# Top-k attention group: TensorE's depthwise products split around the value products, exponentials ahead of the second count, and the product with the rank mask on GpSimd

## The chip, the cores and the metric

One core of a Trainium2 chip runs the whole program. The metric is the device time of one execution in microseconds. The engines are TensorE (PE in the profile, with PEld for its weight loads), VectorE (DVE), ScalarE (ACT), GpSimd (POOL) and SyncE (SP). Each works through a queue of its own in order; they meet through semaphores.

## The reference

The program is a chain of four convolution blocks on an input of 8 x 64 x 32 x 32 numbers. The change lies in the first block, in a sparse attention with 8 heads of 8 channels over the 256 tokens of the low band of a wavelet split. Cut to that part:

```python
q = _l2norm(q); k = _l2norm(k)
attn = jnp.clip(jnp.einsum('bhnd,bhmd->bhnm', q, k) * scale, -32.0, 32.0)
_, idx = jax.lax.top_k(attn, k_num)              # k_num = 128 of 256
attn = jnp.where(mask_of(idx), attn, -1e9)
attn = jax.nn.softmax(attn, axis=-1)
out = jnp.einsum('bhnm,bhmd->bhnd', attn, v)
...
y = depthwise_conv3x3(high, dw_w)                # 192 channels, beside the attention
```

For each row of 256 scores the 128 largest are kept, and a softmax over them weighs the values. The depthwise 3 x 3 convolution of the three high bands doesn't depend on the attention.

## The kernel before

The function `top_k` handles 32 groups (`GROUPS`). A group is four tiles of 128 rows by 256 scores. The rows' 128th largest score is found like this: ScalarE counts by a sign with a running sum how many scores lie above a threshold, VectorE improves the threshold, and after two such rounds and a last count the threshold lies a few ranks off. VectorE then takes the 16 largest scores under the threshold (two rounds of eight), and picks the one of the right rank with a mask `hot`.

The engines work on neighbouring groups at once. In the round of group g:

- VectorE runs `select(g)`: L844 masks the scores into WK, then the first eight (`best8`, L833), striking them out (L839), the mask `hot` (L853), `aim(g + 1)` (L814, L816), which waits for the first count of the next group, the second eight, the product `picked` (L861), its sum `kth` (L863), `settle(g + 1)` (L822, L826), which waits for the second count, and four instructions for EP (L872), the exponentials of the kept scores. `aim` and `settle` write the threshold that the next count needs.
- ScalarE runs the first count of group g + 1 (`count_start`, L740), the copy of the transposed weights of g - 1 (`weights`, L773), the second count (`count_aim`, L748), the exponentials of g + 1 (L766), the last count (`count_last`, L758), the copy of sums (L779) and sometimes a copy of a depthwise bank (L786).
- TensorE runs the scores of group g + 1 (L673), which overwrite the bank of group g - 1 and so wait until EP of g - 1 is written (`chosen`), the transposes of EP of g - 1 (`turn`, L686), the products with the values (L700), which wait for ScalarE's copy, and its share of the depthwise products (L711): 6 units (3 bands x 2 banks) of 9 taps, 54 products, two to a group, in groups 0 to 26. A unit begins when ScalarE has copied the unit before it out of the one bank they share. One product has two records in the trace.
- GpSimd makes 27 diagonal matrices for the depthwise products at the start (L612), clears a tile (L614), and then makes one product for each group (`after`, L618), which is read after the last group; VectorE waits for it (`checked`) two groups later, before it writes `best` again.

Group 0's counts and exponentials are issued ahead of the loop, in an order of their own.

Of the kernel before, what the change touches and what calls it, by code (L numbers as in the profile page):

```python
# [193 lines left out]
def program(nc, A, C, out):  # L194
# [3 lines left out]
    with outer:  # L198
# [350 lines left out]
        def top_k(st, sb, sem):  # L549
# [29 lines left out]
            SUMSj = SUMS[:, :, :, :, :].rearrange("p (b a j) c n d -> p b a (j c) (n d)", b=NB, a=2)  # L579
            slots = K["slots"][:, :].rearrange("p (u s) -> p u s", u=4)  # L580
            pieces = [(s, k, tap) for s in range(3) for k in range(2) for tap in range(TAPS)]
            SHARE = 2

            def unit(t, g, u):

# [16 lines left out]
                return t.rearrange("p u n -> p (u n)")  # L602

            def piece_of(g):
                return pieces[SHARE * g:SHARE * g + SHARE]

            with nc.Block() as blk:
                @blk.gpsimd
                def _(g):
                    for s in range(3):  # L610
                        for tap in range(TAPS):
                            g.tensor_scalar(DIAG[:, s, tap, :], K["ident"][:, :], HE[:, s, tap:tap + 1], None, ALU.mult)  # L612
                        g.drain().then_inc(diag, 1)
                    g.memset(zero[:, :], 0.0)  # L614
                    g.drain().then_inc(zeroed, 1)
                    for n in range(GROUPS):
                        g.wait_ge(ranked, n + 1)
                        g.tensor_tensor(after[:, n, :, :], hot[:, n % 2, :, :], best[:, n % 2, :, 1:CAND + 1],  # L618
                                        ALU.mult).then_inc(checked, 1)

# [41 lines left out]
                @blk.tensor  # L662
                def _(t):
                    def scores(g):
                        b, hh = g // 8, g % 8
                        tok = slice(b * NTOK, b * NTOK + NTOK)
                        if g >= 2:
                            t.wait_ge(chosen, g - 1)
                        for nt in range(2):
                            for par in range(2):  # L670
                                r = 64 * par + 32 * (hh // 4)
                                o = b * NTOK + 128 * nt
                                mm = t.matmul(PS[:, 2 * (g % 2) + par, NTOK * nt:NTOK * nt + NTOK],  # L673
                                              QM[r:r + 32, hh % 4, o:o + 128], qk_all[r:r + 32, 1, tok],
                                              start=True, stop=True)
                        mm.then_inc(s_ps, 1)

                    def turn(g):

                        t.wait_ge(chosen, g + 1)  # L680
                        if g:
                            t.wait_ge(pt_sb, g)
                        for u in range(4):
                            for mt in range(2):
                                c = 256 * (u % 2) + 128 * mt
                                mm = t.transpose(PS[:, 4 + u // 2, c:c + 128], EP[:, g % 2, u, 128 * mt:128 * mt + 128],  # L686
                                                 K["ident"][:, :])
                        mm.then_inc(turned, 1)

                    def values(g):  # L690
                        b, hh = g // 8, g % 8
                        t.wait_ge(pt_sb, g + 1)
                        if g:
                            t.wait_ge(o_sb, g)
                        for par in range(2):
                            for nt in range(2):
                                u = 2 * par + nt
                                for mt in range(2):
                                    c = ((b * 16 + hh + 8 * par) * 2 + mt) * D1
                                    mm = t.matmul(PS[:, 6, D1 * u:D1 * u + D1], PT[:, u, 128 * mt:128 * mt + 128],  # L700
                                                  VTf[:, c:c + D1], start=(mt == 0), stop=(mt == 1))
                        mm.then_inc(o_ps, 1)

                    def depthwise(g):

                        for s, k, tap in piece_of(g):
                            if tap == 0:
                                t.wait_ge(diag, s + 1)
                                if s or k:
                                    t.wait_ge(dw_sb, 2 * s + k)  # L710
                            mm = t.matmul(PS[:, 7, :], DIAG[:, s, tap, :],  # L711
                                          HI[:, s, 2 * k:2 * k + 2, tap // 3:tap // 3 + HW2, tap % 3:tap % 3 + HW2],
                                          start=(tap == 0), stop=(tap == TAPS - 1))
                            if tap == TAPS - 1:
                                mm.then_inc(dw_ps, 1)

                    t.wait_ge(queried, 1)
                    scores(0)
                    for g in range(GROUPS):
                        if g + 1 < GROUPS:  # L720
                            t.wait_ge(queried, min(g + 2, 4))
                            scores(g + 1)
                        if g:
                            turn(g - 1)
                            values(g - 1)
                        depthwise(g)
                    turn(GROUPS - 1)
                    values(GROUPS - 1)
                    t.wait_ge(redo_in, 1)
                    t.matmul(PS[:, 4, 0:1], ones[:, :], n_missed[:, :], start=True, stop=True).then_inc(redo_ps, 1)  # L730

                @blk.scalar
                def _(a):
# [59 lines left out]
                    for g in range(GROUPS):  # L793
                        if g + 1 < GROUPS:
                            count_start(g + 1)
                        if g:
                            weights(g - 1)
                        if g + 1 < GROUPS:
                            count_aim(g + 1)
                            exponentials(g + 1)  # L800
                            count_last(g + 1)
                        if g:
                            sums(g - 1)
                        take_depthwise(g)
# [5 lines left out]
                def _(v):  # L810
# [31 lines left out]
                    def select(g):  # L842
                        v.wait_ge(signed, g + 1)
                        v.scalar_tensor_tensor(out=WK[:, :, :], in0=sign[:, g % 2], scalar=TAKEN, in1=scored(g),  # L844
                                               op0=ALU.mult, op1=ALU.min)
                        v.tensor_scalar(need[:, :], over[:, g % 2], -0.5, None, ALU.mult)
                        if g >= 2:
                            v.wait_ge(checked, g - 1)
                        v.tensor_scalar(best[:, g % 2, :, 0], nthr[:, g % 2], -1.0, None, ALU.mult)
                        v.drain().then_inc(cut, 1)  # L850
                        best8(g, 0)
                        strike(g, 0)
                        v.tensor_tensor(hot[:, g % 2], slots, need[:, :].unsqueeze(2).broadcast_to([128, 4, CAND]),  # L853
                                        ALU.is_equal)
                        if g + 1 < GROUPS:
                            aim(g + 1)
                        else:
                            v.drain()
                        best8(g, 1)
                        v.sem_inc(ranked, 1)  # L860
                        v.tensor_tensor(picked[:, :, :], hot[:, g % 2], best[:, g % 2, :, 0:CAND], ALU.mult)  # L861
                        v.drain()
                        v.tensor_reduce(kth[:, g, :], picked[:, :, :], AX.X, ALU.add)  # L863
                        if g + 1 < GROUPS:
                            settle(g + 1)
                        else:
                            v.drain()
                        v.wait_ge(e_sb, g + 1)
                        if g >= 2:
                            v.wait_ge(turned, g - 1)  # L870
                        for u in range(4):
                            v.scalar_tensor_tensor(out=EP[:, g % 2, u, :], in0=scored(g)[:, u, :],  # L872
                                                   scalar=kth[:, g, u:u + 1], in1=E[:, g % 2, u, :],
                                                   op0=ALU.is_ge, op1=ALU.mult)
                        v.drain().then_inc(chosen, 1)
# [6 lines left out]
                    for g in range(GROUPS):  # L882
                        select(g)
                    v.memset(ones[:, :], 1.0)
                    v.wait_ge(checked, GROUPS)
                    v.tensor_reduce(later[:, :], after[:, :, :, :].rearrange("p g u s -> p (g u) s"), AX.X, ALU.add)
                    v.drain()
                    v.tensor_tensor(missed[:, :], later[:, :], kth[:, :, :].rearrange("p g u -> p (g u)"), ALU.is_ge)
# [1460 lines left out]
```

## Time and profile before

| | us |
|---|---|
| median of 3 runs | 3963.75 (3952.57 to 3967.2) |
| the profiled execution | 3959.45 |
| its span, first to last instruction | 3957.7 |
| VectorE busy over the span | 3075.9 (78%) |
| ScalarE busy | 2901.6 (73%) |
| TensorE busy | 3311.5 (84%) |
| GpSimd busy | 909.0 (23%) |

The span holds all four blocks; the top-k groups lie between about 100 and 460 us. Times in rows are microseconds from the span's start, and the mean of one instruction is in ns. A row of the timeline gives start, length, engine, line, operation, output and input, and in brackets how long the engine stood idle before it and what ended that. The windows' columns are the length, the busy time of PE, PEld, DVE, ACT and POOL with their instructions, the granted TensorE clock as a share of 2.4 GHz, the DMA share and GB/s.

### The profile page before, as it was taken

How to read it: one execution, taken by the hardware profiler on the slowest of the kernel's cores; microseconds unless marked ns; L12 is line 12 of the kernel's file. 1: busy time of each engine (PE TensorE's matmuls, PEld its weight loads, DVE VectorE, ACT ScalarE, POOL GpSimd, SP SyncE). 2: the span in 40 equal slices, each digit the busy share in tenths (PEclk: the TensorE clock that was granted, in tenths of full speed). 3: DMA queues.
4: the chain of work that ended last, by engine and by line, in shares of the span. 5: the costliest groups of instructions: out<-in, count | busy, mean ns of one | idle time of the engine just before them, and what ended most of it. 6: DMA issues, size and time to landing. Idle time of an engine off the chain costs nothing. (4 is left out here: it accounts for less than half of the span.)

```text
span 3957.7 us, 58571 instructions
## 1 busy us (share of the span) xinstructions
PE 3311.5 (84%) x22186; PEld 1315.6 (33%) x22186; DVE 3075.9 (78%) x3332; ACT 2901.6 (73%) x2954; POOL 909.0 (23%) x974
## 2 busy tenths in 40 slices
PE   3788648999999999899999999997686787786666
PEld 2455414233333333332333334433232232232212
DVE  5777666999999999579999999993376666666555
ACT  1767523999999999479999999991356665656655
POOL 1100000000000000000000000000577777777775
PEclk7666578999999999999999999998798897898677
DMA  2200000000000000000000000000213123123211
GB/s 47 103 1 1 1 0 4 1 2 2 1 1 1 2 2 1 1 1 2 1 1 1 1 2 1 2 1 16 55 53 74 53 58 74 53 62 70 58 53 43
DMA packets 117620, 89.55 MB, mean 23 GB/s; under 512 B 96496, under 2 KB 98576, under 8 KB 117340
## 3 DMA queue, kind: packets, MB, share of 16 engines
q0 software_dynamic: 28672, 58.78, 5.3%
q1 hardware_dynamic: 87036, 26.30, 3.0%
q8 instruction: 197, 3.23, 0.3%
q10 hardware_dynamic: 1632, 0.56, 0.1%
q14 instruction: 83, 0.68, 0.1%
HBM read 65.60 MB, written 19.96 MB: 22 GB/s over the span
## 5 line engine op out<-in xcount | busy, mean ns | idle before, releaser
L1579 ACT ACTIVATE adder_layer_Z<-adder_layer_CP,AN 128x2048 f32 x984 | 1873.3, 2005 | 31.4 <-PE PS L1540 30.5
L1540 PE MATMUL PS<-adder_layer_Z,c_adder_out 128*32 128x512 f32 x16896 | 1843.2, 593 | 57.6 <-ACT adder_layer_Z L1579 32.5
L1625 DVE TENSOR_SCALAR adder_layer_Z<-adder_layer_CP,AW 128x2048 f32 x1128 | 1369.7, 1281 | 44.8 <-PE PS L1540 30.7
L1540 PEld LDWEIGHTS PS<-adder_layer_Z,c_adder_out 128*32 128x32 f32 x16896 | 645.4, 110 | 1255.1 <-issue 1180.8
L1996 POOL DMA_INDIRECT sampler_G<-neighbours,sampler_IDX x896 | 853.4, 952 | 373.7 <-issue 272.9
L2283 ACT ACTIVATE sampler_HY<-PS,G_hat 128x512 f32<-128x512 f32 x512 | 308.9, 685 | 266.3 <-PE PS L2162 205.4
L1632 DVE SCALAR_TENSOR_TENSOR adder_layer_Z<-adder_layer_CP,AW,adder_layer_Z 128x1024 f32<-128x1024 f32 x384 | 476.4, 1282 | 33.5 <-issue 33.5
L2055 DVE TENSOR_TENSOR sampler_G<-sampler_G,PS 128x1792 f32<-128x1792 f32 x64 | 129.4, 2021 | 157.9 <-DMA sampler_G<-neighbours,sampler_IDX 152.7
L2285 ACT ACTIVATE sampler_HY<-sampler_HY 128x2048 f32<-128x2048 f32 x128 | 244.5, 1910 | 9.0 <-issue 0.4
L1497 POOL MEMSET XP<- 128x4624 f32 x1 | 4.0, 3952 | 1044.2 <-PE PS L1556 1044.2
L1492 POOL MEMSET adder_layer_CP<- 128x4624 f32 x2 | 7.9, 3954 | 1020.0 <-POOLq L1487 1019.8
L2086 DVE TENSOR_TENSOR P<-sampler_HY,PS 128x2048 f32<-128x2048 f32 x64 | 146.4, 2287 | 99.3 <-PE PS L2218 92.7
L2059 DVE TENSOR_REDUCE sampler_VAL<-sampler_G 128x448 f32<-128x1792 f32 x64 | 208.5, 3258 | 5.1
L2171 PE MATMUL PS<-sampler_HXM,G_spread 32*128 32x512 f32 x128 | 86.7, 763 | 134.1 <-DVEq L2088 133.5
L2179 PE MATMUL PS<-c_ident,sampler_VAL 128*128 128x128 f32 (+1 forms) x256 | 56.0, 357 | 151.0 <-DVEq L2061 150.9
L2086 DVE TENSOR_TENSOR RAW<-sampler_HY,PS 128x2048 f32<-128x2048 f32 x64 | 146.4, 2287 | 18.3 <-issue 10.0
L700 PE MATMUL PS<-VT,top_k_PT 128*128 128x9 f32 x512 | 100.0, 334 | 56.5 <-ACT top_k_PT L773 56.5
L1767 PE MATMUL PS<-XP,WB 128*128 128x512 f32 x288 | 136.3, 630 | 11.5 <-ACT sampler_HT L1822 8.5
L700 PEld LDWEIGHTS PS<-VT,top_k_PT 128*128 128x128 f32 x512 | 97.0, 291 | 66.5 <-ACT top_k_PT L773 66.5
L740 ACT ACTIVATE top_k_junk<-PS,START 128x256 f32<-128x256 f32 x128 | 59.0, 473 | 80.6 <-PE PS L673 80.5
L2179 PEld LDWEIGHTS PS<-c_ident,sampler_VAL 128*128 128x128 f32 (+1 forms) x256 | 33.4, 168 | 227.5 <-DVEq L2061 216.4
L2262 ACT ACTIVATE sampler_VT<-PS 128x384 f32<-128x384 f32 x64 | 30.8, 482 | 97.5 <-PE PS L2179 97.5
(380 smaller groups left out, 2862.6 us busy)
## 6 DMA issues: line engine op xcount, KB each, us to landing
sampler_G<-neighbours,sampler_IDX POOLq DMA_INDIRECT x896
neighbours<-top_k_zero SPq DMA_DIRECT2D x16, 578.0 KB, 7.0
neighbours<-sampler_HT SPq DMA_DIRECT2D x256, 32.0 KB, 1.7
X<-in_x SPq DMA_DIRECT2D x8, 256.0 KB, 6.2
out<-X SPq DMA_DIRECT2D x8, 256.0 KB, 3.1
P<-in_L_conv_conv_w SPq DMA_DIRECT2D x4, 144.0 KB
P<-in_L_conv_add_w SPq DMA_DIRECT2D x4, 144.0 KB
RAW<-in_L_conv_w SPq DMA_DIRECT2D x4, 144.0 KB
```

What stands on the lines that cost most here:

```text
L700: mm = t.matmul(PS[:, 6, D1 * u:D1 * u + D1], PT[:, u, 128 * mt:128 * mt + 128], VTf[:, c:c + D1], start=(mt == 0), stop=(mt == 1))
L1540: mm = t.matmul(PS[32 * j:32 * j + 32, k, :], K["adder_out"][:, 32 * i:32 * i + 32], Z[:, r % SLOTS, j, c:c + BANK], start=False, stop=Fal ...
L1579: op = a.activation(z(r, j), seen(ch, ty, tx), ACT.Relu, bias=ANf[:, weight(ty, tx, j, i)])
L1625: op = v.tensor_scalar(z(r, j), seen(ch, ty, taps[0]), AWf[:, weight(ty, taps[0], j, i)], 0.0, ALU.subtract, ALU.max)
L1632: op = v.scalar_tensor_tensor(out=z(r, j)[:, b], in0=seen(ch, ty, tx)[:, b], scalar=AWf[:, weight(ty, tx, j, i)], in1=z(r, j)[:, b], op0=A ...
L1767: mm = t.matmul(pre(k), w[:, tap, :], src[:, y:y + 16, x:x + W], start=(tap == 0), stop=(last and tap == TAPS - 1))
L1996: g.indirect_dma_start(G[th % RING][:, k, :], None, tables[b], bass.IndirectOffsetOnAxis(ap=IDX[:, b % 2, step, k:k + 1], axis=0))\
L2055: v.tensor_tensor(g3, g3, WP.unsqueeze(2).broadcast_to([128, GK * 4, CG]), ALU.mult)
L2059: v.tensor_reduce(VAL[:, th % 2, :, :], gt[:, :, :].rearrange("p k (q c) -> p k c q", q=4), AX.X, ALU.add)
L2086: v.tensor_tensor(M[part][:, :, :], HY[:, part], HXB.unsqueeze(1).broadcast_to([128, HATS, BANK]), ALU.mult)
L2283: a.activation(HY[:, part, j, :], PYB, ACT.Abs, bias=GR["hat"][:, c:c + 1])
L2285: a.activation(HY[:, part].rearrange("p c f -> p (c f)"), HY[:, part].rearrange("p c f -> p (c f)"), ACT.Relu, scale=-1.0, bias=1.0)\
```

## The change

Four edits in `top_k`. The depthwise products of a unit are dealt over five groups (2, 2, 2, 2, 1), so that they reach to group 29, and of the two of a group the first is issued between the transposes and the products with the values, the second behind them. ScalarE issues the exponentials of group g + 1 before its second count instead of behind it. GpSimd makes `picked` as well as `after`, and `checked` counts two for a group. VectorE issues `settle` directly behind the second eight, and then waits for GpSimd's `picked` before the sum `kth`, which now lies between `settle` and EP.

```diff
-            SHARE = 2
+            SPAN = 5
             def piece_of(g):
-                return pieces[SHARE * g:SHARE * g + SHARE]
+                first = TAPS * (g // SPAN)
+                return pieces[first + 2 * (g % SPAN):min(first + 2 * (g % SPAN) + 2, first + TAPS)]
...
                         g.wait_ge(ranked, n + 1)
+                        g.tensor_tensor(picked[:, :, :], hot[:, n % 2], best[:, n % 2, :, 0:CAND],
+                                        ALU.mult).then_inc(checked, 1)
                         g.tensor_tensor(after[:, n, :, :], hot[:, n % 2, :, :], best[:, n % 2, :, 1:CAND + 1],
                                         ALU.mult).then_inc(checked, 1)
...
-                    def depthwise(g):
+                    def depthwise(g, part):
-                        for s, k, tap in piece_of(g):
+                        for s, k, tap in piece_of(g)[part:part + 1]:
...
                             turn(g - 1)
+                        depthwise(g, 0)
+                        if g:
                             values(g - 1)
-                        depthwise(g)
+                        depthwise(g, 1)
...
                         if g + 1 < GROUPS:
+                            exponentials(g + 1)
                             count_aim(g + 1)
-                            exponentials(g + 1)
                             count_last(g + 1)
...
                         if g >= 2:
-                            v.wait_ge(checked, g - 1)
+                            v.wait_ge(checked, 2 * g - 2)
...
                         v.sem_inc(ranked, 1)
-                        v.tensor_tensor(picked[:, :, :], hot[:, g % 2], best[:, g % 2, :, 0:CAND], ALU.mult)
-                        v.drain()
-                        v.tensor_reduce(kth[:, g, :], picked[:, :, :], AX.X, ALU.add)
                         if g + 1 < GROUPS:
                             settle(g + 1)
-                        else:
-                            v.drain()
+                        v.wait_ge(checked, 2 * g + 1)
+                        v.tensor_reduce(kth[:, g, :], picked[:, :, :], AX.X, ALU.add)
+                        v.drain()
...
-                    v.wait_ge(checked, GROUPS)
+                    v.wait_ge(checked, 2 * GROUPS)
```

## Rows read from the trace of the kernel before

**Rows 1.** Waits, 100 to 470 us: engine, line, releaser; total, times, longest.
```profile
DVE top_k_nthr L814 <- ACTq L742: 19.5, 15, 2.8
```

**Rows 2.** Windows: the top-k steps, the last four, and 5 us after rows 5.
```profile
100.70:443.60 342.90, 271.76 (x1066) 180.88 (x1067) 273.08 (x930) 246.44 (x840) 17.03 (x43) 0.63 0.09 30
...
403.20:443.60 40.40, 29.41 (x131) 24.85 (x131) 34.95 (x120) 32.26 (x109) 1.24 (x4) 0.54 0.00 1
...
385.00:390.00 5.00, 3.69 (x18) 3.28 (x16) 3.30 (x12) 4.74 (x15) 0.31 (x1) 0.50 0.00 0
395.00:400.00 5.00, 2.81 (x26) 2.39 (x22) 3.79 (x16) 4.54 (x16) 0.31 (x1) 1.00 0.01 3
```

**Rows 3.** Timeline, VectorE in a quick group, and one L844 of another.
```profile
301.46 1.22 DVE L844 SCALAR_TENSOR_TENSOR top_k_WK<-top_k_sign,PS 128x1024 f32<-128x1024 f32 x1 [0.69 <-ACTq L760]
...
306.16 0.15 DVE L814 TENSOR_TENSOR top_k_nthr<-top_k_above,SLOPE 128x4 f32<-128x4 f32 x1
...
308.20 0.38 DVE L861 TENSOR_TENSOR top_k_picked<-top_k_hot,top_k_best 128x64 f32<-128x64 f32 x1
...
308.66 0.22 DVE L863 TENSOR_REDUCE top_k_kth<-top_k_picked 128x4 f32<-128x64 f32 x1
308.80 0.15 DVE L822 SCALAR_TENSOR_TENSOR top_k_above<-top_k_above,SLOPE 128x4 f32<-128x4 f32 x1
...
309.40 1.66 DVE L872 SCALAR_TENSOR_TENSOR top_k_EP<-PS,top_k_kth,top_k_E 128x256 f32<-128x256 f32 x4 [0.20 <-issue]
...
311.56 1.22 DVE L844 SCALAR_TENSOR_TENSOR top_k_WK<-top_k_sign,PS 128x1024 f32<-128x1024 f32 x1 [0.51 <-ACTq L760]
...
198.71 1.22 DVE L844 SCALAR_TENSOR_TENSOR top_k_WK<-top_k_sign,PS 128x1024 f32<-128x1024 f32 x1 [0.20 <-ACTq L760]
```

**Rows 4.** Timeline, TensorE's scores and ScalarE in the quick group.
```profile
302.04 1.13 PE L673 MATMUL PS<-qk,top_k_QM 32*128 32x256 f32 x8
...
306.62 0.47 ACT L748 ACTIVATE top_k_junk<-PS,top_k_nthr 128x256 f32<-128x256 f32 x1 [0.29 <-DVEq L817]
...
308.66 1.02 ACT L766 ACTIVATE top_k_E<-PS 128x1024 f32<-128x1024 f32 x1
...
309.58 0.47 ACT L758 ACTIVATE top_k_sign<-PS,top_k_nthr 128x256 f32<-128x256 f32 x1
```

**Rows 5.** Timeline, TensorE in a slow group.
```profile
381.63 2.08 PE L673 MATMUL PS<-qk,top_k_QM 32*128 32x256 f32 x8
383.64 1.97 PE L686 MATMUL PS<-c_ident,top_k_EP 128*128 128x128 f32 x8
386.93 3.59 PE L700 MATMUL PS<-VT,top_k_PT 128*128 128x9 f32 x16 [1.31 <-ACT top_k_PT L773]
390.36 3.76 PE L711 MATMUL PS<-HI,XP 128*128 128x512 f32 x4
394.05 1.20 PE L673 MATMUL PS<-qk,top_k_QM 32*128 32x256 f32 x8
```

**Rows 6.** Timeline, ScalarE and VectorE in the slow group.
```profile
383.76 0.47 ACT L740 ACTIVATE top_k_junk<-PS,START 128x256 f32<-128x256 f32 x1 [4.23 <-PE PS L673]
...
386.77 0.47 ACT L748 ACTIVATE top_k_junk<-PS,top_k_nthr 128x256 f32<-128x256 f32 x1
...
388.75 0.17 DVE L822 SCALAR_TENSOR_TENSOR top_k_above<-top_k_above,SLOPE 128x4 f32<-128x4 f32 x1 [0.28 <-ACTq L750]
...
391.70 1.22 DVE L844 SCALAR_TENSOR_TENSOR top_k_WK<-top_k_sign,PS 128x1024 f32<-128x1024 f32 x1 [0.69 <-ACTq L760]
```

**Rows 7.** Timeline, GpSimd at the start and around group 0.
```profile
89.03 7.30 POOL L612 TENSOR_SCALAR XP<-c_ident,HE 128x128 f32<-128x128 f32 x9 [83.92 <-POOLq L250]
...
96.44 3.78 PE L711 MATMUL PS<-HI,XP 128*128 128x512 f32 x4 [2.88 <-POOLq L613]
...
107.52 0.23 DVE L861 TENSOR_TENSOR top_k_picked<-top_k_hot,top_k_best 128x64 f32<-128x64 f32 x1
108.67 0.31 POOL L618 TENSOR_TENSOR top_k_after<-top_k_hot,top_k_best 128x64 f32<-128x64 f32 x1 [0.18 <-issue]
```

## The prediction

> **What bounds the kernel now.** I first read the total of one wait and the windows of the top-k stretch. The 32 groups' marks L844 start 31 equal steps from end to end of the stretch of [rows 2]: 342.90 us, 11.06 us a step, under a twelfth of the span of 3957.7. Nothing else is edited, so no more than a few per cent of the time is at stake. VectorE is busy 273.08 of the 342.90 us and stands 19.5 us in front of L814, the aim, for a count by ScalarE [rows 1, 2].
>
> Then the timeline of one quick group [rows 3, 4]. VectorE goes from L844 at 301.46 to the next at 311.56: a step of 10.10 us. Its marks: aim (L814) 4.70 after L844; settle (L822) 2.64 after the aim; EP (L872) 0.60 after settle; next L844 2.16 after EP. The end of this step hangs on ScalarE: the second count starts 0.46 after the aim, the exponentials stand behind it, and only behind them (0.92 later) the last count at 309.58, although settle had its numbers by about 309.2. L844 waits 0.51 for that count.
>
> Then a slow group on TensorE [rows 5]: scores to scores 394.05 - 381.63 = 12.42 us, made of scores 2.01, turn 1.97, a wait of 1.32 for ScalarE's copy, values 3.43 and two depthwise products 3.69. There TensorE's queue is the step: the scores come right behind the depthwise products, the first count waits 4.23 us for them, and from that count's start it is 391.70 - 383.76 = 7.94 us to the next L844 [rows 6]. The granted clock was 0.50 (1.2 GHz) there, and 1.00 (2.4 GHz) in the stretch after the two products in one run [rows 2, 5]. At 2.4 GHz the scores take 1.13 instead of 2.08 [rows 4, 5]. So the mean of 11.06 is a mixture of 10.10 (VectorE with ScalarE) and 11.5 to 13 (TensorE at half clock).
>
> **The change part by part.**
>
> *Product on GpSimd.* VectorE loses L861: 0.46 us from its start to the reduction's [rows 3]. GpSimd gains 32 products like the one it has, 0.31 each [rows 7]. Its answer comes in time if it is there when settle is over: product behind the second best-eight, at the time at which L861 starts now (aim + 2.04), + 0.31, + the hand-over. No row shows VectorE waiting for GpSimd; the nearest is TensorE released by GpSimd's nine diagonals, which end at 89.03 + 7.30 = 96.33 and release at 96.44: 0.11 [rows 7]. That gives aim + 2.46, and the answer is wanted at about aim + 2.9. It costs nothing while a cover of about 0.45 us holds; beyond it, each us late costs one us a group. What it can collide with: L861 took 0.38 beside GpSimd's product and 0.23 in group 0, where GpSimd was not running it [rows 3, 7]. GpSimd's second product will now run beside settle, so 0 to 0.15 a group; I take 0.05.
> In group 0 the new product queues behind the diagonals and the memset, to 108.67 [rows 7]; with 0.31 and 0.11 its reduction starts at 109.1 instead of about 107.8. Once, about +1 us.
>
> *Settle ahead of the reduction, exponentials ahead of the second count.* Settle now starts when the second count is read: 388.75 - 386.77 = 1.98 behind that count's start [rows 6], that is aim + 0.46 + 1.98 = aim + 2.44 instead of 2.64. The last count no longer has the exponentials in front, so ScalarE ends early (0.45 behind settle + 1.98 = settle + 2.43). On VectorE the reduction now lies between settle and EP: its 0.22 and a drain of 0.08 (from L861's end to the reduction's start) make 0.30 [rows 3]. EP at settle + 0.90, 1.66 long, then at least the 0.20 that stands before an L844 which waits for nothing longer [rows 3]: settle + 2.76. The VectorE step is 4.70 + 2.44 + 2.76 = **9.90**, with the collision 9.95 (bounds 9.90 to 10.05).
> But the exponentials are now queued in front of the second count. The second count, with the copy ahead of it, starts 386.77 - 383.76 = 3.01 behind the first count's start [rows 6]; the exponentials put their 309.58 - 308.66 = 0.92 [rows 4] between: 3.93. They are hidden only while the first count starts by L844 + 1.23.
>
> *Depthwise products split.* One product (3.69 / 2 = 1.85 at half clock) goes into the wait between turn and values, 1.32 long there [rows 5]; the other stays behind the values. The scores then wait for EP instead of TensorE's queue. EP's drain ends about when L844 starts. At full clock the scores end 1.13 later and the count starts 0.05 behind them, L844 + 1.18: inside the limit, so 9.95 holds. At half clock it starts 2.13 later (383.76 - 381.63); the second count at 2.13 + 3.93 = L844 + 6.06, settle + 1.98, L844 + 2.76: a step of **10.80**. And where TensorE stays at half clock throughout with two products, its queue is 2.01 + 1.97 + 1.85 + 3.43 + 1.85 = **11.11**; the copy is there in time, since values could start 5.30 behind the scores [rows 5] and turn and product take 5.83. The last group of each five has one product, so 10.80 at half clock. The two or three steps without depthwise, now 10.10 (40.40 us for four, at a clock of 0.54 [rows 2]), become 10.80 at half clock. In the kernel before, three units begin on the second product of a pair and wait for ScalarE's copy; with five groups to a unit none does. It is in the mean that I start from.
>
> **Which clock.** This decides between the three steps and cannot be read off. In the rows the clock is up behind two depthwise products in one run [rows 2, 5], and it lies near half where there are none [rows 2]. After the change no two stand together, but one stands right behind the turn, and TensorE has fewer gaps while it is the bound. I take a mixture, as before: of 31 steps 13 at 9.95, 10 at 10.80, 8 at 11.11: 129.4 + 108.0 + 88.9 = 326.3, with group 0 327.3. Against 342.9 that is **-15.6 us**. The profiled execution goes from 3959.45 to about 3944; the median of the runs shown is 3963.75, 4.3 above it, so I say **3948**.
>
> The Trainium skill, TensorE: Matmul & The Clock Gate, "Part 4: PE-mode transpose", says that a transpose does not count as TensorE activity and that the full clock does not come on for it. By that, the product behind the turn gains no help from it, and the clock would stay down. The granted clock near half in the groups of scores, turn and values alone agrees [rows 2], but no row shows a turn with a product behind it.
>
> **The rivals.** *The clock stays at half.* For it: no run of two products is left, and the last four steps at 0.54. Against it: turn and product together are as long an unbroken stretch as the pair was. All 31 steps: 24 at 11.11 and 7 at 10.80, 342.2, with group 0 343.2: +0.3, **3964**, no change. Chance 0.25. This is where the sentence of the Trainium skill above leads.
>
> *The clock stays up.* 29 steps at 9.90, two without depthwise at 10.80, 308.7, with group 0 309.7: -33.2, **3930.5**. For it: TensorE's work is more evenly spread. Against it: at full clock a group leaves TensorE idle for over 2 us in front of the scores. Chance 0.15.
>
> *Slower: a product that starts alone shows its load of weights.* Place: TensorE's queue at half clock, where the products now stand behind the turn and behind the values. Sixteen values products with their sixteen loads take 3.43, 0.21 a load [rows 5]; four such loads laid open a group (two records to a product) make the queue 11.11 + 0.86 = 11.97, and 24 x 0.86 gives +21: **3985**. It decides from 11.95 a step. Against it: the pair's second product loads its weights within the same 3.69. Chance 0.06.
>
> *GpSimd's answer comes late.* With 1 us more than 0.42 from ranking to answer, 0.55 of it shows at 31 steps, +17, and the gain is gone: **3965**. The 0.11 speaks against. Chance 0.04; under a third of this goes above +0.5%.
>
> The mixture holds 0.50, with its own range of -8 to -24: 3940 to 3956.
>
> **The numbers.** One execution to the next of this kernel differs by up to 0.4%, so 0.5% (20 us) is about what can be told from no change. Faster by more: the clock that stays up, 0.15, and under a third of the mixture (more than about 17 steps at 9.95), 0.15: 0.30. Slower by more: 0.06 and 0.01: 0.07. Within: 0.63. The range leaves out half of the full-clock case and the slower ends: 3930 to 3967.
>
> **What would show it.** Right: L814's idle for the first count falls from 19.5 to under 6 us; the reduction behind settle, with no wait for GpSimd; L844 to L844 at 9.9 to 10.0 where the scores take 1.13 and near 10.8 where they take 2.08; the wait of the values for the copy nearly gone. Wrong: second counts that start with VectorE idle before settle by more than a us in groups with scores of 1.13; a granted clock at 0.50 over the whole stretch (then no gain) or above 0.9 (then twice the gain); GpSimd named in front of the reduction; depthwise products of over 2 us each.

## The result and the profile after

The changed kernel takes 3945.94 us (median of 12 runs, 3940.97 to 3948.07). The kernel before, timed beside it in more runs than stood in the table, takes 3955.34 (12 runs, 3952.36 to 3967.2). The ratio is 0.9972, with a 95% interval of 0.9963 to 0.998: 0.3% faster, some 9 to 11 us. The forecast was 3948, 15.6 us below the kernel before. The profiled execution spans 3941.0 us instead of 3957.7; the line numbers of the changed kernel are 5 higher around L844 (L849 masks the scores, L827 is settle).

The windows of the changed kernel over its 31 steps, columns as in [rows 2]:

```profile
100.80:430.70 329.90, 253.23 (x1065) 173.94 (x1065) 261.48 (x899) 244.70 (x841) 25.22 (x74) 0.65 0.09 31
```

342.90 us have become 329.90: 13.0 less where 15.6 were forecast. The waits of the same stretch (engine, line, releaser; total, times, longest) and two groups of the view by line (the last field is the idle time in front of them):

```profile
ACT top_k_junk L745 <- PE PS L676: 58.7, 30, 2.9
DVE top_k_above L827 <- ACTq L755: 42.5, 32, 2.0
...
PE PS L703 <- ACT top_k_PT L778: 4.5, 8, 1.3
```
```profile
L869 DVE TENSOR_REDUCE top_k_kth<-top_k_picked 128x4 f32<-128x64 f32 x32 | 7.0, 220 | 5.0 <-POOL top_k_picked L619 1.1 <-issue 0.5
...
L819 DVE TENSOR_TENSOR top_k_nthr<-top_k_above,SLOPE 128x4 f32<-128x4 f32 x31 | 4.9, 157 | 0.0
```

The aim (L819) no longer waits at all, where it waited 19.5 us [rows 1]. VectorE now waits one stage later: 42.5 us in front of settle, for the second count. GpSimd's answer costs next to nothing: 1.1 us, in two waits. The values (L703) wait 4.5 us for the copy; the kernel before had 56.5 there:

```profile
PE PS L700 <- ACT top_k_PT L773: 56.5, 32, 2.2
```

One usual group of the changed kernel, in the timeline, all engines:

```profile
250.85 1.22 DVE L849 SCALAR_TENSOR_TENSOR top_k_WK<-top_k_sign,PS 128x1024 f32<-128x1024 f32 x1
250.90 2.08 PE L676 MATMUL PS<-qk,top_k_QM 32*128 32x256 f32 x8
...
252.90 1.97 PE L689 MATMUL PS<-c_ident,top_k_EP 128*128 128x128 f32 x8
253.01 0.47 ACT L745 ACTIVATE top_k_junk<-PS,START 128x256 f32<-128x256 f32 x1 [2.15 <-PE PS L676]
...
254.66 1.91 PE L714 MATMUL PS<-HI,XP 128*128 128x512 f32 x2
255.10 1.02 ACT L778 ACTIVATE top_k_PT<-PS 128x1024 f32<-128x1024 f32 x1 [0.15 <-issue]
...
255.55 0.16 DVE L819 TENSOR_TENSOR top_k_nthr<-top_k_above,SLOPE 128x4 f32<-128x4 f32 x1
...
256.02 1.02 ACT L771 ACTIVATE top_k_E<-PS 128x1024 f32<-128x1024 f32 x1
...
256.37 2.18 PE L703 MATMUL PS<-VT,top_k_PT 128*128 128x9 f32 x16
256.93 0.48 ACT L753 ACTIVATE top_k_junk<-PS,top_k_nthr 128x256 f32<-128x256 f32 x1
...
257.58 0.31 POOL L619 TENSOR_TENSOR top_k_picked<-top_k_hot,top_k_best 128x64 f32<-128x64 f32 x1 [10.19 <-DVEq L839]
...
258.92 0.16 DVE L827 SCALAR_TENSOR_TENSOR top_k_above<-top_k_above,SLOPE 128x4 f32<-128x4 f32 x1 [1.44 <-ACTq L755]
...
259.39 0.47 ACT L763 ACTIVATE top_k_sign<-PS,top_k_nthr 128x256 f32<-128x256 f32 x1 [0.52 <-DVEq L833]
259.44 0.22 DVE L869 TENSOR_REDUCE top_k_kth<-top_k_picked 128x4 f32<-128x64 f32 x1
259.82 1.66 DVE L875 SCALAR_TENSOR_TENSOR top_k_EP<-PS,top_k_kth,top_k_E 128x256 f32<-128x256 f32 x4 [0.16 <-issue]
...
261.61 1.22 DVE L849 SCALAR_TENSOR_TENSOR top_k_WK<-top_k_sign,PS 128x1024 f32<-128x1024 f32 x1
```

The step is 261.61 - 250.85 = 10.76. The first depthwise product fills TensorE's wait for the copy, and the scores start 0.05 behind L849: TensorE's queue is off the path, as intended. But the scores run at half clock (2.08), the first count starts 2.16 behind L849, and ScalarE then makes its row without a gap: count, copy, exponentials, second count, 256.93 - 253.01 = 3.92 after the first count's start. The aim was ready 0.46 behind 255.55, at 256.01, so the second count is 0.92 late, and that is what the exponentials in front of it put in (256.93 - 256.02 = 0.91). VectorE stands still for 1.44 before settle, and then has the reduction to make before EP.

Of the 31 steps 24 have scores of 2.08, and these take 10.63 to 11.09, nearly all 10.76. Six have scores of 1.36 to 1.66 and take 10.04 to 10.35; group 0's step is 10.41. The granted clock of the group above, from windows on its scores, transposes and first product, on the stretch behind, and on the next group's scores and transposes:

```profile
250.90:256.40 5.50, 5.50 (x20) 3.55 (x20) 5.10 (x19) 3.23 (x10) 0.00 (x0) 0.50 0.00 0
257.20:260.40 3.20, 1.35 (x13) 1.26 (x12) 1.40 (x6) 2.68 (x13) 0.57 (x2) 1.00 0.00 0
260.80:266.00 5.20, 4.35 (x17) 3.38 (x18) 4.88 (x17) 3.29 (x14) 0.00 (x0) 0.50 0.01 2
```

In this group the clock goes up to 2.4 GHz behind scores, transposes and product, the values and the second product run at it, and it is at 1.2 GHz again when the next scores start. The mean, 0.65, is near that of before (0.63), but the part at full clock falls mostly behind the scores. In six steps with the same order of work the clock stays at 0.50 from end to end; one of them is shown with the account of the prediction.

### The profile page after: what moved, and what is told of

It reads as the page before. It is cut to its first block and busy times, and to the rows that moved or that the text cites. A ratio compares the mean times of both kernels' runs of the same rounds, so it can differ in the third digit from the quotient of the medians.

```text
span 3941.0 us, 58570 instructions
## 1 busy us (share of the span) xinstructions
PE 3287.7 (83%) x22186; PEld 1307.8 (33%) x22186; DVE 3065.3 (78%) x3300; ACT 2899.5 (74%) x2954; POOL 914.9 (23%) x1006
## 5 line engine op out<-in xcount | busy, mean ns | idle before, releaser
L676 PE MATMUL PS<-qk,top_k_QM 32*128 32x256 f32 x256 | 62.6, 633 | 78.3 <-DVEq L878 73.0
L2192 PE MATMUL PS<-sampler_VT,DC 128*64 128x128 f32 (+1 forms) x512 | 100.8, 340 | 0.0
```

Source lines behind the costliest of these rows:

```text
L2192: t.matmul(PS[64 * h:64 * h + 64, 1, 128 * (tl % 4):128 * (tl % 4) + 128], DC[0:n, c, :], VT[0:n, th % (LAG + 1), c, :], start=False, stop ...
```

## The experiments

All ratios are to the kernel before on the same chip, with 95% intervals. Sums of steps are from the first to the last mask of a group in the profile: 343.0 us before, 329.9 after.

**1. The exponentials behind the second count again**, the rest of the change kept:

```diff
                         if g + 1 < GROUPS:
-                            exponentials(g + 1)
                             count_aim(g + 1)
+                            exponentials(g + 1)
                             count_last(g + 1)
```

> The changed kernel with the exponentials put back behind the second count; all else changed. Theory A (with scores at half clock the exponentials hold the second count back: first count 2.13 behind L849, 3.93 more to the second count): the step falls to second count + 4.94 = 10.10 at either clock, 31 steps 313 us against 329.9, about 15 us below the changed kernel, ratio to before near 0.993. Theory B (the exponentials ahead of the count are part of the gain): steps stay at 10.8 or grow, time at or above the changed kernel's, ratio 0.997 to 1.000.

Measured: 3931.79 us, ratio 0.9936 (0.9924 to 0.9948), 14 us below the changed kernel's median. The steps sum to 316.4. A step in its timeline:

```profile
304.44 1.22 DVE L849 SCALAR_TENSOR_TENSOR top_k_WK<-top_k_sign,PS 128x1024 f32<-128x1024 f32 x1 [0.38 <-ACTq L765]
...
306.35 0.47 ACT L745 ACTIVATE top_k_junk<-PS,START 128x256 f32<-128x256 f32 x1 [1.17 <-PE PS L676]
...
309.60 0.47 ACT L753 ACTIVATE top_k_junk<-PS,top_k_nthr 128x256 f32<-128x256 f32 x1
...
314.54 1.22 DVE L849 SCALAR_TENSOR_TENSOR top_k_WK<-top_k_sign,PS 128x1024 f32<-128x1024 f32 x1 [0.38 <-ACTq L765]
```

From the second count to the next mask it is 314.54 - 309.60 = 4.94, the step 10.10, and the scores of this step took 2.08. 23 of the 31 steps are 10.09 to 10.18. Seven are 10.4 to 10.8, with scores that started 0.4 late behind TensorE's queue, which takes 10.73 from scores to scores there (212.19 to 222.92) at a clock of 0.50. Theory A holds: the edit of the exponentials costs time in this kernel.

**2. The exponentials alone**, the same two lines exchanged in the kernel before.

> The kernel before with the exponentials ahead of the second count and nothing else. Theory A: in groups in which the scores are late the second count comes 0.92 later, settle to L844 gets 0.2 shorter; the depthwise pair in front of the scores stays; steps 10.3 to 13.8, slower than before by 5 to 20 us (ratio 1.001 to 1.005). Theory B: faster than before by 5 us or more, since the last count no longer waits for the exponentials.

Measured: 3954.49 us, 1.0002 (0.9989 to 1.0014): no difference. The steps of its profile sum to 339.0, 4 us less than before, which the time does not show. Neither theory's size came. Quick steps became shorter, 9.77 instead of 10.10, as theory B has it; but in the groups with late scores the time from the first count to the next mask grew from 7.94 [rows 6] to 166.39 - 158.04 = 8.35:

```profile
158.04 0.47 ACT L740 ACTIVATE top_k_junk<-PS,START 128x256 f32<-128x256 f32 x1 [4.25 <-PE PS L673]
...
161.95 0.48 ACT L748 ACTIVATE top_k_junk<-PS,top_k_nthr 128x256 f32<-128x256 f32 x1
...
166.39 1.22 DVE L844 SCALAR_TENSOR_TENSOR top_k_WK<-top_k_sign,PS 128x1024 f32<-128x1024 f32 x1 [0.19 <-ACTq L760]
```

Each theory had taken into account only one of the two. The same exchange gives where the scores are early and takes where they are late.

**3. The split alone**, that is the edits to `piece_of`, `depthwise` and TensorE's loop, in the kernel before.

> The kernel before with the depthwise products dealt over five groups and split around the values, and nothing else. Theory A (the split alone takes TensorE's queue off the path; step then by ScalarE, 10.10 at either clock): 313 us for 31 steps, about 28 us less than the kernel before's profile, ratio about 0.993, more than the whole change gives. Theory B (the gain needs the other two edits): a ratio of 0.997 or above.

Measured: 3929.31 us, 0.9929 (0.9917 to 0.9942), 27 us below the kernel before and 17 below the whole change. The steps sum to 314.2; 27 of 31 are 10.08 to 10.19, nearly all with scores of 2.08. Theory A holds: the split brings all of the gain. Its two halves, the dealing over five groups and the place of the two products, were not run apart; the waits for a bank's copy that the first half removes were 2.3 us in the kernel before (three waits of L711 for L786). A step:

```profile
271.88 2.08 PE L674 MATMUL PS<-qk,top_k_QM 32*128 32x256 f32 x8 [1.47 <-DVEq L878]
272.21 1.22 DVE L847 SCALAR_TENSOR_TENSOR top_k_WK<-top_k_sign,PS 128x1024 f32<-128x1024 f32 x1 [0.51 <-ACTq L763]
...
274.00 0.47 ACT L743 ACTIVATE top_k_junk<-PS,START 128x256 f32<-128x256 f32 x1 [1.53 <-PE PS L674]
...
277.37 0.47 ACT L751 ACTIVATE top_k_junk<-PS,top_k_nthr 128x256 f32<-128x256 f32 x1 [0.27 <-DVEq L820]
...
282.30 1.22 DVE L847 SCALAR_TENSOR_TENSOR top_k_WK<-top_k_sign,PS 128x1024 f32<-128x1024 f32 x1 [0.50 <-ACTq L763]
```

The scores start 0.33 ahead of the mask, since EP is written while ScalarE still counts. The second count waits for the aim (0.27), not for ScalarE's own row. So half-clock scores are hidden here. The four longer steps, 10.35 to 10.46, follow rounds in which TensorE's queue took 10.64 to 10.73 at half clock.

**4. The product on GpSimd and settle ahead of the reduction, alone**, in the kernel before.

> The kernel before with the mask product on GpSimd and settle ahead of the reduction, and nothing else. Theory A (ScalarE's exponentials and last count end the quick step, TensorE's queue the slow one, so VectorE's 0.46 are off the path): no difference, ratio 0.999 to 1.001, quick steps still 10.10. Theory B (VectorE bounds): 0.2 to 0.4 a step, ratio 0.997 to 0.998.

Measured: 3952.27 us, 0.999 (0.998 to 0.9999), the edge of theory A's band. The quick steps stay at 10.08 to 10.10: VectorE's 0.46 were off their path. The steps sum to 338.1 instead of 343.0, all in the slow ones; what is left in the time is too small to pursue.

**5. The split and the exponentials, without the GpSimd part**: experiment 3 with the two lines exchanged.

> The kernel before with the split depthwise products and the exponentials ahead of the second count; product and reduction stay on VectorE ahead of settle, so that VectorE does them while it waits for the late second count. Theory A (of the changed kernel's 10.76 at half clock the exponentials make 0.35 and the reduction, now behind settle and so no longer inside that wait, 0.31): 10.45 a step with scores of 2.08, some 322 us for 31, ratio about 0.9955, between the split alone and the changed kernel. Theory B (the exponentials alone make the whole 0.66): 10.76 as in the changed kernel, ratio 0.997.

Measured: 3934.48 us, 0.9945 (0.9931 to 0.9959). 20 steps of 10.44 to 10.46, ten of about 9.78, nine of them with scores of 1.13; by these ten the sum is 317.1 and not the forecast 322. A step at half clock:

```profile
257.14 1.22 DVE L847 SCALAR_TENSOR_TENSOR top_k_WK<-top_k_sign,PS 128x1024 f32<-128x1024 f32 x1 [0.19 <-ACTq L763]
...
265.14 0.16 DVE L825 SCALAR_TENSOR_TENSOR top_k_above<-top_k_above,SLOPE 128x4 f32<-128x4 f32 x1 [0.58 <-ACTq L753]
265.74 1.66 DVE L875 SCALAR_TENSOR_TENSOR top_k_EP<-PS,top_k_kth,top_k_E 128x256 f32<-128x256 f32 x4 [0.20 <-issue]
267.59 1.22 DVE L847 SCALAR_TENSOR_TENSOR top_k_WK<-top_k_sign,PS 128x1024 f32<-128x1024 f32 x1 [0.19 <-ACTq L763]
```

VectorE waits 0.58 for the count instead of 1.44, because product and reduction stand inside that wait; from settle to the next mask it is 2.45 instead of 261.61 - 258.92 = 2.69. Theory A holds: in the changed kernel, with the reduction behind settle, the wait is empty and the reduction is on the path.

**6. The copy behind the last count**, in the changed kernel; the value products come one group later:

```diff
                         depthwise(g, 0)
-                        if g:
-                            values(g - 1)
+                        if g >= 2:
+                            values(g - 2)
...
                             count_start(g + 1)
-                        if g:
-                            weights(g - 1)
                         if g + 1 < GROUPS:
                             exponentials(g + 1)
...
                             count_last(g + 1)
                         if g:
-                            sums(g - 1)
+                            weights(g - 1)
+                        if g >= 2:
+                            sums(g - 2)
```

> The changed kernel with ScalarE's copy of the transposed weights moved behind the last count, and so the value products one group later; exponentials still ahead of the second count, product still on GpSimd. Theory A (at half clock the step of 10.76 is first count + copy + exponentials + second count; with the copy out of that row the second count waits for the aim again): second count at aim + 0.46, then VectorE's settle, reduction, EP: 9.90 a step at either clock, 307 us for 31, ratio about 0.991. Theory B (the scores at half clock set the step by themselves): steps stay near 10.8.

Measured: 3935.89 us, 0.9938 (0.9924 to 0.9952); the steps sum to 316.0. 17 steps of 9.78 to 9.86 at scores of 2.08: with the copy out of ScalarE's row the step is that of theory A. But 11 steps are 10.68 to 10.73, and their scores start over 0.9 behind the mask: TensorE's queue sets those. It takes 10.73 from scores to scores at half clock (161.25 to 171.98), and the granted clock over the stretch is 0.58. The total is no lower than experiment 1's.

**7. The same, with the product and the reduction left on VectorE**: experiments 3 and 6 together, the exponentials ahead of the second count, without the GpSimd part.

> The kernel before with the split depthwise products, the exponentials ahead of the second count and the copy behind the last count; the product and the reduction stay on VectorE ahead of settle. Theory A (the reduction behind settle costs 0.3 on the path, the product on VectorE costs 0.2 in front of settle): settle at aim + 2.64, next L-mark of the group 2.44 behind it: 9.78 a step, 303 us for 31, ratio about 0.990, some 3 us below the kernel with the product on GpSimd. Theory B (the product on GpSimd is worth its 0.46 on VectorE): this one is slower than the other by 5 us or more.

Measured: 3930.35 us, 0.9925 (0.9911 to 0.9939). 22 of 31 steps are 9.73 to 9.79, as forecast to 0.05; six wait for TensorE, and all 31 sum to 308.0 where 303 was forecast. 5.5 us below experiment 6, so theory A by the sign. Its 0.3 less 0.2 a step is only part of that: 0.07 shows in the quick steps (9.78 for 9.85), and in six steps instead of twelve the scores start late, which the theory does not cover. Against the split alone the steps sum to 6 us less, but the two times cannot be told apart (0.9925 and 0.9929).

**8. More work for TensorE ahead of the scores**, in the changed kernel: a product of 256 columns that nothing reads.

```diff
                         depthwise(g, 1)
+                        t.matmul(PS[:, 4, 0:NTOK], K["ident"][:, :], qk_all[:, 0, 0:NTOK], start=True, stop=True)
```

> The changed kernel with one product of 256 columns added on TensorE behind the second depthwise product of each group, where TensorE stands idle ahead of the scores; the output is not touched. Theory A (the clock of the scores decides between steps of 10.0 and 10.76): the granted clock over the steps rises above 0.65, more scores take under 1.7, and each of these has a step of 10.0 to 10.4; time below the changed kernel's by 3 to 15 us. Theory B (the clock is up somewhere else, or the step doesn't hang on it): scores that take 1.1 to 1.4 with steps of 10.76, or the time unchanged or longer by up to 0.9 a step.

Measured: 3947.15 us, 0.9968 (0.9956 to 0.998), as the changed kernel. The granted clock over the steps went from 0.65 to 0.72, and eleven scores took 1.13. Ten of their steps are 9.84 to 9.86, one 10.18:

```profile
285.69 1.22 DVE L850 SCALAR_TENSOR_TENSOR top_k_WK<-top_k_sign,PS 128x1024 f32<-128x1024 f32 x1
285.74 1.13 PE L676 MATMUL PS<-qk,top_k_QM 32*128 32x256 f32 x8 [2.03 <-DVEq L879]
...
295.54 1.22 DVE L850 SCALAR_TENSOR_TENSOR top_k_WK<-top_k_sign,PS 128x1024 f32<-128x1024 f32 x1
```

So the clock of the scores does decide between 9.85 and 10.76 in the changed kernel, where 10.0 to 10.4 was expected for the shorter step. The forecast gain of 3 to 15 us did not come: five steps take 11.2 to 11.6, where the added product stands in front of the scores. The steps' sum is 322.9, 7 us less, but the time does not show it.

**9. Do transposes count for the clock?** The kernel before, with each group's transposes made four times in the rounds without depthwise products:

```diff
-                        for u in range(4):
+                        for u in 4 * list(range(4)) if g >= 27 else range(4):
```

> The kernel before with the transposes of each group made four times over in the rounds without depthwise products (group 27 on); output as before, the end of the stretch longer. Theory A (transposes count as activity for the clock): the granted clock, 0.50 there in the kernel before but for a rest of the stretch before, goes up to 1.00 behind or in the run of 32 transposes. Theory B (the Trainium skill, TensorE: Matmul and The Clock Gate, Part 4: a transpose does not count): 0.50 throughout, transposes at about 0.25 us each.

One run: 3973.67 us (the added transposes lengthen it). Its timeline of TensorE, and the granted clock ahead of and in the run of transposes:

```profile
416.32 2.07 PE L673 MATMUL PS<-qk,top_k_QM 32*128 32x256 f32 x8 [3.15 <-DVEq L875]
418.33 4.78 PE L686 MATMUL PS<-c_ident,top_k_EP 128*128 128x128 f32 x32
```
```profile
414.00:418.30 4.30, 1.98 (x8) 1.26 (x8) 3.65 (x11) 2.55 (x10) 0.00 (x0) 0.50 0.00 2
420.80:424.20 3.40, 2.31 (x22) 2.07 (x19) 2.62 (x10) 1.06 (x2) 0.31 (x1) 1.00 0.00 0
```

In the kernel before, with one set of transposes, it is 0.50 there:

```profile
408.20:443.60 35.40, 26.61 (x114) 22.81 (x115) 30.28 (x103) 28.61 (x98) 1.24 (x4) 0.50 0.00 1
```

Here it goes up to 1.00 inside the run. Theory A holds in this one execution: transposes count.

## Why the prediction came out as it did

The time lies in the range. The sign is right, and so is the cause of the gain, the split; that the two other edits would add to it is wrong. The sum was too large: 15.6 us forecast, 13.0 in the steps of the profile, 9.4 between the medians.

- **The split** did what was worked out. TensorE's queue is off the path, the values' wait for the copy went from 56.5 us to 4.5, and the scores start with the mask. Alone it takes 27 us (experiment 3). I never worked it out without the other two edits; by the term that I gave the steps without depthwise products, 10.10 at half clock, it was to be had from the same rows.
- **The half-clock step** was forecast as 10.80 and measured 10.76, by the row that was forecast: first count at 2.13 (2.16), then 3.93 to the second count (3.92), 1.98 to settle (1.99), 2.76 to the mask (2.69). Experiments 1, 5 and 6 take the exponentials, the reduction and the copy out of this row one by one, and the half-clock step falls to 10.10, 10.45 and 9.85.
- **The full-clock step** was 9.95 with a collision of 0.05. With scores of 1.13 it is 9.85 (experiment 8): there is no collision to be seen.
- **The mixture** is the term that was mis-sized: 13 steps at 9.95, 10 at 10.80, 8 at 11.11. Measured: none at full-clock length, six between 10.04 and 10.35, 24 near 10.76, and only one above 10.8. The quick steps didn't come, because the clock is mostly down when the scores start. The queue of 11.11 didn't come, even in the six steps in which the clock stayed at 0.50. TensorE's row, without idle time, and the window on it:

```profile
164.91 2.08 PE L676 MATMUL PS<-qk,top_k_QM 32*128 32x256 f32 x8
166.92 1.97 PE L689 MATMUL PS<-c_ident,top_k_EP 128*128 128x128 f32 x8
168.68 1.92 PE L714 MATMUL PS<-HI,XP 128*128 128x512 f32 x2
170.38 3.42 PE L703 MATMUL PS<-VT,top_k_PT 128*128 128x9 f32 x16
173.66 2.06 PE L714 MATMUL PS<-HI,XP 128*128 128x512 f32 x2
175.67 2.08 PE L676 MATMUL PS<-qk,top_k_QM 32*128 32x256 f32 x8
```
```profile
164.86:175.62 10.76, 10.76 (x37) 7.31 (x36) 8.43 (x29) 7.84 (x28) 0.58 (x2) 0.50 0.73 290
```

From start to start it is 2.01 + 1.76 + 1.70 + 3.28 + 2.01 = 10.76. The prediction took the transposes at their length of 1.97, read where TensorE waited behind them, and the values at 3.43, read behind that wait; with no wait between them they are 1.76 and 3.28, and the two products 3.71 instead of 3.69. Experiments 1 and 6, where this queue is the bound, have 10.73. So at half clock the queue is just below the half-clock step, and no third kind of step is left. The two errors nearly cancel: the mean step is 10.64 where 326.3 / 31 = 10.53 was forecast. That the size came out so near is luck.

- **The clock** is up in part of 24 of the 31 steps, and in none of those six, which have the same order of work and less idle time. What decides is not shown.
- **GpSimd's answer** is in time: product done 108.73 + 0.31 = 109.04 in group 0, reduction at 109.08 after a wait of 0.67; the only other wait, 0.45, is in the last group, which has no settle. Group 0's reduction came at 109.1, as forecast.
- **The rivals.** A clock that stays at half did not come: the mean is 0.65, and transposes count (experiment 9). It was also mispriced by the 11.11: at 10.76 a step it would be some 333.6 for 31 steps, an estimate, and so a gain of 9 and not none; the measured 329.9 lies between it and the forecast's 326.3. Weight loads laid open did not come either: the two products, each on its own, take 3.71 where the pair took 3.69. The rule that I weighed from the Trainium skill (TensorE: Matmul & The Clock Gate, "Part 4: PE-mode transpose") does not hold in these runs: in experiment 9 the clock rose to 1.00 inside a run of transposes. The half-clock rows without depthwise products, which I read as agreeing with it, showed only scores and eight transposes.
- **The two other edits** are the part that the prediction didn't see as a loss. On top of the split, the GpSimd part makes the steps' sum 316.4 instead of 314.2, the exponentials 317.1, both together 329.9. Each takes away what hid the other: the exponentials make the second count late, and settle ahead of the reduction leaves VectorE nothing to do while it waits. Of the 12.9 us between experiment 5 and the changed kernel, 24 half-clock steps at 0.31 make 7.4 and group 0's wait for GpSimd 0.7; the rest goes with the clock, which in experiment 5 gave full-speed scores in nine steps, and was not separated.

The kernel before was profiled and first timed in executions some 4 to 8 us above its later median of 3955, so part of the distance between 15.6 and 9.4 is that reference. The span fell by 16.7 in the profile, 13.0 of it in the steps; the rest, outside the changed stretch, is not explained.

## What to carry to other kernels

When several engines meet once in every group, price an edit by the chain for each state in which the group is met, here early and late scores: the same exchange of two instructions shortened the one step by 0.33 and lengthened the other by 0.4. An instruction that stands in another's wait costs nothing, and moving it out of that wait, even by taking half of it to an idle engine, can put the rest on the path. A queue added up from lengths that were read beside a wait can come out too long: 11.11 here for 10.76. And time the edits one at a time: one of the three parts here brought 27 us, and the other two gave 17 of them back.

## What the runs showed of the hardware

A run of 32 transposes brought TensorE's granted clock from 0.50 to 1.00 (experiment 9), which I had not expected; 8 transposes behind 8 score products did not (0.50 from 408.2 to 443.6 in the kernel before). And in the changed kernel TensorE had no idle time from 154.15 to 175.67, and the granted clock stayed at 0.50. The mean granted clock says little by itself: at 0.63 before the change, 0.65 after it and 0.58 in experiment 6 with a shorter stretch, what counted was whether an instruction on the path, in the changed kernel the scores, was in the part at full clock; in experiments 1 and 3 most scores ran at half clock and were hidden. And in group 0 of the changed kernel VectorE's reduction started 0.04 us after the end of GpSimd's product.
